# One tanh gate and one gelu a unit in the gated FFN, aggregates copied ahead of the silus in the GNN, and constants set by engines instead of transfers

### What is the reference?

```python
x = x + gnn(layernorm(x), adj)          # x [64,256,256], adj [64,256,256]
    # h = silu(rmsnorm((eps*x + adj @ x) @ W1 + b1) * w);  out = h @ W2 + b2      W1 [256,1024]
x = x + ffn(layernorm(x))               # 16384 rows, FFN 1024, P = 8
    # t = max_d(x[d] + Wt[f,d]) + bt                     (tropical product)
    # cvx = max_p(t*sl_cvx + of_cvx);  ccv = min_p(t*sl_ccv + of_ccv)
    # trop = s*cvx + (1-s)*ccv,  s = sigmoid(alpha)
    # classical = gelu(x @ Wc + bc);  g = sigmoid(x @ Wg + bg)
    # out = (g*trop + (1-g)*classical) @ Wd + bd
```

### Which lines change?

Prepare: the fills of `vx` and `ax` with one and of `awt` and `vwt` with nought, which were transfers issued from ScalarE's queue, become four activations and four memsets. The selection patterns move from prepare to SyncE's queue in the first GNN step. The coefficients and the gate's bias get a factor of 0.5.

GNN: TensorE forms the next aggregates after the second projected tile, not after the third. ScalarE copies them before its first silu, not after its fourth.

Tropical: GpSimd's second load of rows is issued after the first feature instead of at the start.

FFN: the gate becomes a tanh of half the argument, as sigmoid(z) = (1 + tanh(z/2))/2, and each unit reads one gelu (always from slot 1) and one gate (always from slot 0). VectorE's three closing operations become two: x - gelu/2, then (tanh + 1) times that. The sum of cvx and ccv is now a transfer with accumulation that GpSimd issues, and so is the addition of the bias bd, which TensorE did with a product of the identity; `ccv` has two buffers. Pieces carry their whole offsets, so two tensor-tensor folds become scalar-tensor-tensor ones.

```diff
@@ -190,22 +191,12 @@
             @block.scalar
             def _(act):
-                one, nought = (io["sel"][0, k:k + 1, :].partition_broadcast(HALF - SEL) for k in range(2))
-                for x, row, last in ((s.vx, one, 0), (s.ax, one, 0), (s.awt, nought, PARTS), (s.vwt, nought, PARTS)):
-                    for p0 in (SEL, HALF + SEL):
-                        flat = x[p0 + last:p0 + HALF - SEL]
-                        flat = flat.rearrange("p a b -> p (a b)") if last == 0 else \
-                            flat.rearrange("p a b g f -> p (a b g f)")
-                        flat = flat.rearrange("p (r f) -> p r f", f=P)
-                        act.dma_start(flat, row[last:].to_broadcast(list(flat.shape))).then_inc(const_in, 16)
-                for n in range(2):
-                    for g in range(2):
-                        for p0 in (0, HALF):
-                            act.dma_start(s.awt[p0:p0 + SEL, n, :, g], io["sel"]).then_inc(const_in, 16)
-                            for k in range(2):
-                                act.dma_start(s.vwt[p0 + k:p0 + SEL:2, n, :, g], io["sel"][k::2, k::2])\
-                                    .then_inc(const_in, 16)
+                act.wait_ge(one_done, 1)
+                for x in (s.vx, s.ax):
+                    for p0 in (PAD, HALF + PAD):
+                        act.activation(x[p0:p0 + PAD].rearrange("p a b -> p (a b)"),
+                                       one[p0:p0 + PAD].to_broadcast([PAD, D // UNIT * BANK]), ACT.Identity)\
+                            .then_inc(const_set, 1)
                 act.wait_ge(turned, 1)
                 act.activation(part[:, 0], psw[:], ACT.Identity).then_inc(part_done, 1)
                 act.wait_ge(rest_done, 1)
@@ -217,6 +208,10 @@
             @block.vector
             def _(dve):
+                dve.memset(one[:], 1.0).then_inc(one_done, 1)
+                for w in (s.awt, s.vwt):
+                    for p0 in (PAD, HALF + PAD):
+                        dve.memset(w[p0:p0 + PAD], 0.0).then_inc(const_set, 1)
                 dve.wait_ge(ldw, 48)
                 dve.wait_ge(w_done, 1)
                 for f in range(FT):
...
                 for n in range(4):
                     for f in range(FT):
-                        dve.tensor_scalar(s.coef[:, n, f], s.coef[:, n, f], sig[:, n // 2, f:f + 1], None,
-                                          ALU.mult).then_inc(coef_done, 1)
+                        dve.tensor_scalar(s.coef[:, n, f], s.coef[:, n, f], sig[:, n // 2, f:f + 1], 0.5,
+                                          ALU.mult, ALU.mult).then_inc(coef_done, 1)
+                dve.tensor_scalar(s.bg[:], s.bg[:], 0.5, None, ALU.mult).then_inc(coef_done, 1)
 def stage_gnn(s):
...
@@ -342,6 +339,18 @@
                         sp.wait_ge(xn_done, (i + 1) * TT)
                         sp.wait_ge(xb_done, i + 1)
                         load_x(i + 2, par)
+                    if is0(i):
+                        picks()
+                def picks():
+                    for n in range(2):
+                        for g in range(2):
+                            for p0 in (0, HALF):
+                                sp.dma_start(s.awt[p0:p0 + SEL, n, :, g], io["sel"]).then_inc(pick_in, 16)
+                                for k in range(2):
+                                    sp.dma_start(s.vwt[p0 + k:p0 + SEL:2, n, :, g], io["sel"][k::2, k::2])\
+                                        .then_inc(pick_in, 16)
                 for par in range(2):
                     load_x(par, par)
...
@@ -454,11 +464,11 @@
                         project(i - 1, 1 - par, (0,))
                     squares(i)
                     if not is0(i):
-                        project(i - 1, 1 - par, range(1, TT - 1))
+                        project(i - 1, 1 - par, (1,))
                     if not last:
                         aggregate(i + 1, 1 - par)
                     if not is0(i):
-                        project(i - 1, 1 - par, (TT - 1,))
+                        project(i - 1, 1 - par, range(2, TT))
                 steps(pe, NI, step)
                 project(NI - 1, 1, range(TT))
...
@@ -504,9 +514,9 @@
                         sides(i + 1, 1 - par)
                     act.wait_ge(rs_done, i * RS_STEPS + 1)
                     act.activation(root[:], var[:], ACT.Sqrt).then_inc(root_done, 1)
+                    if not last:
+                        aggregates(i + 1, 1 - par)
                     for f in range(FT):
-                        if f == FT // 2 and not last:
-                            aggregates(i + 1, 1 - par)
                         act.wait_ge(v_done, i * 2 + f // (FT // 2) + 1)
                         act.activation(h[:, par, f], h[:, par, f], ACT.Silu, scale=s.rw[:, f:f + 1])\
                             .then_inc(silu_done, 1)
...
@@ -999,6 +1008,8 @@
                                 pool.tensor_scalar(grun[:, g], grun[:, g], BIG,
                                                    s.wt[:, half * GF + g, e + 1:e + 2], ALU.min, ALU.max)\
                                     .then_inc(g_maxed, 1)
+                        if half == 0 and d == 0:
...
@@ -1137,10 +1148,12 @@
     C0, C1 = 1, 3
-    ORDER = ("x_pair", "end_sum", "c_pair", "end_sub", "c_pair2", "end_mul", "c_merge2",
-             "x_6", "c_4", "x_chain", "c_5", "x_7", "c_6", "c_7")
+    ORDER = ("x_pair", "c_pair", "c_pair2", "c_merge2", "x_6", "c_4", "end_sub", "x_chain", "c_5", "end_mul",
+             "x_7", "c_6", "c_7")
     DV = len(ORDER)
-    ENDS = 3
+    ENDS = 2
     POS = {name: k + 1 for k, name in enumerate(ORDER)}
     FIRST = {name: ENDS + k + 1 for k, name in enumerate(x for x in ORDER if x[:4] != "end_")}
...
-        AHEAD = 4
...
@@ -1265,24 +1282,36 @@
             @block.gpsimd
             def _(pool):
-                pool.wait_ge(tables_done, 5)
+                pool.wait_ge(tables_done, 3)
                 for f in range(FT):
                     for m in range(CHAIN):
                         slope = dif[:, 0, f, m + 1:m + 2] if m < CHAIN - 1 else s.coef[:, 0, f, CHAIN:CHAIN + 1]
                         pool.tensor_scalar(diag[:, f, m], s.ident[:], slope, None, ALU.mult).then_inc(diag_done, 1)
-                def step(i, h, par):
+                def add_last(i, f):
+                    if f < FT - 1:
+                        pool.wait_ge(alu_done, done(i, f + 1, "end_mul"))
+                    elif is_last(i):
+                        pool.wait_ge(alu_done, NI * FT * DV + ENDS)
+                    else:
+                        pool.wait_ge(alu_done, done(i + 1, 0, "end_mul"))
+                    pool.dma_start(cl[:, i % 2, f], gate[:, f % GR], accum_op=ALU.add).then_inc(added[i % 2][f % 2], 16)
+                def add_bias(i):
+                    pool.wait_ge(ld_x1, i * 16 + 16)
+                    pool.dma_start(x1[:], s.bd[:].unsqueeze(1).to_broadcast([P, TT, D]), accum_op=ALU.add)\
+                        .then_inc(bias_in, 16)
+                for i in range(NI):
                     for f in range(FT):
-                        if f < FT - 1:
-                            pool.wait_ge(alu_done, done(i, f + 1, "end_mul"))
-                        elif is_last(i):
-                            pool.wait_ge(alu_done, NI * FT * DV + ENDS)
-                        else:
-                            pool.wait_ge(alu_done, done(i + 1, 0, "end_mul"))
-                        pool.dma_start(cl[:, par, f], cvx[:, f % 2], accum_op=ALU.add).then_inc(added[par][f % 2], 16)
-                for i in range(NI):
-                    step(i, i // 2, i % 2)
+                        if i > 0 or f > 0:
+                            add_last(i - (f == 0), (f - 1) % FT)
+                        pool.wait_ge(alu_done, done(i, f, "c_7"))
+                        pool.dma_start(cvx[:, f % 2], ccv[:, f % 2], accum_op=ALU.add).then_inc(summed[f % 2], 16)
+                        if f == 1 and i > 0:
+                            add_bias(i - 1)
+                add_last(NI - 1, FT - 1)
+                add_bias(NI - 1)
             @block.tensor
             def _(pe):
...
@@ -1301,11 +1330,11 @@
                 def product_ahead(i, f, par, k, banks=range(NB)):
-                    if is_last(i) and f >= FT - 2:
+                    ahead = f + 1 + k
+                    if is_last(i) and ahead >= FT:
                         return
-                    ahead = f - f % 2 + 2 + k
-                    product(i * (2 * FT) + (AHEAD + 2 * f + k), wg if f % 2 == 0 else wc, ahead % FT,
-                            par if ahead < FT else 1 - par, k, banks)
+                    product(i * (2 * FT) + (AHEAD + 2 * f + k), wc if k == 0 else wg, ahead % FT,
+                            par if ahead < FT else 1 - par, 1 - k, banks)
...
@@ -1324,16 +1353,13 @@
                     if part == 0:
                         for k in range(2):
                             pe.wait_ge(added[par][k], before * ADDS)
```

(161 more changed lines are left out.)

2 lines of the change are left out of this document (removed).

### What does the profiler show before the change?

One profiled execution on the slowest core, in us unless ns is written; L12 is line 12 of the kernel. 1 busy time (PEld: TensorE's weight loads), 2 busy tenths in 40 slices (PEclk: granted clock), 3 DMA queues, 4 the chain that ended last, 5 costly groups with the idle time before them and its releaser, 6 DMA issues. The chain is left out here.

```text
span 14648.6 us, 234529 instructions
## 1 busy us (share of the span) xinstructions
PE 10581.7 (72%) x53340; PEld 3993.9 (27%) x53340; DVE 13902.6 (95%) x12795; ACT 13558.3 (93%) x15112; POOL 11187.0 (76%) x4804
## 2 busy tenths in 40 slices
PE   5997566666666666666666666666666666999999
PEld 3665111111111111111111111111111112454555
DVE  4776899999999999999999999999999998999999
ACT  2444899999999999999999999999999999999998
POOL 1332899999999999999999999999999993000000
PEclk8997899999999999999999999999999999999999
DMA  2114888788888788888888888888888885333333
GB/s 57 46 46 163 276 279 274 269 277 276 278 273 273 271 278 275 274 273 282 276 272 273 276 276 275 273 273 277 276 272 275 273 276 193 82 79 82 83 79 76
DMA packets 1082459, 3280.08 MB, mean 224 GB/s; under 512 B 128520, under 2 KB 354576, under 8 KB 1079318
## 3 DMA queue, kind: packets, MB, share of 16 engines
q1 hardware_dynamic: 973768, 2770.29, 57.3%
q0 software_dynamic: 89216, 493.12, 10.2%
q10 hardware_dynamic: 18644, 6.12, 0.2%
HBM read 3048.44 MB, written 153.57 MB: 219 GB/s over the span
## 5 line engine op out<-in xcount | busy, mean ns | idle before, releaser
L1080 ACT ACTIVATE t_achain<-t_achain 128x976 f32<-128x976 f32 x12240 | 10737.2, 1254 | 47.2 <-PE t_achain L1024 46.9
L1104 DVE SCALAR_TENSOR_TENSOR t_vchain<-t_row,cut,t_vchain 128x992 f32<-128x992 f32 x9144 | 10682.5, 1250 | 56.2 <-DMA t_row<-dx_scratch 49.1
L1024 PE MATMUL t_achain<-ax,awt 64*128 64x464 bf16 (+1 forms) x24576 | 4770.1, 378 | 3502.9 <-ACT t_achain L1080 3156.1
L996 POOL TENSOR_TENSOR t_grun<-t_grun,t_grow 128x1600 f32<-128x1600 f32 x2040 | 7263.1, 3560 | 6.7
L1024 PE MATMUL t_vchain<-vx,vwt 64*128 64x512 bf16 (+1 forms) x18432 | 3616.5, 375 | 70.5 <-DVE t_vchain L1104 38.7
L1024 PEld LDWEIGHTS t_achain<-ax,awt 64*128 64x128 bf16 x24576 | 1179.9, 93 | 7813.8 <-ACT t_achain L1080 7747.7
L999 POOL TENSOR_SCALAR t_grun<-t_grun,wt 128x1600 f32<-128x1600 f32 x2040 | 3232.0, 1584 | 0.1
L1282 POOL DMA_DIRECT2D f_cl<-f_cvx x128 | 109.6, 856 | 2178.0 <-DVE f_cvx L1519 2157.9
L1024 PEld LDWEIGHTS t_vchain<-vx,vwt 64*128 64x128 bf16 x18432 | 910.5, 93 | 994.7 <-DVE t_vchain L1104 946.7
L1445 ACT ACTIVATE f_piece<-f_t,f_rel,coef 128x1024 f32<-128x1024 f32 x768 | 919.1, 1229 | 0.2 <-DVE f_ccv L1570 0.2
L1316 PE MATMUL f_chain<-f_t,f_diag 128*128 128x512 f32 x1536 | 789.9, 640 | 174.0 <-ACT f_chain L1458 167.9
(11 more groups left out here) (129 smaller groups left out, 6921.0 us busy)
## 6 DMA issues: line engine op xcount, KB each, us to landing
t_row<-dx_scratch SPq DMA_DIRECT2D x4608, 496.0 KB, 5.9
t_grow<-dx_scratch POOLq DMA_DIRECT2D x256, 1600.0 KB, 10.8
f_t<-t_scratch SPq DMA_DIRECT2D x128, 512.0 KB, 3.6
f_cl<-f_cvx POOLq DMA_DIRECT2D x128, 512.0 KB, 4.4
t_scratch<-t_vout SPq DMA_DIRECT2D x74, 496.0 KB, 5.4
vx<-dxs_scratch SPq DMA_DIRECT2D x576, 48.0 KB
vx<-dxs_scratch SPq DMA_DIRECT2D x576, 45.0 KB
dxs_scratch<-n_part SPq DMA_DIRECT2D x96, 256.0 KB, 3.2
```

What stands on the lines that cost most here:

```text
L996: pool.tensor_tensor(grun[:, f], old, src, ALU.add).then_inc(g_moved, 1)
L1024: mm = pe.matmul(chain[:, lo:hi], weights[p0:p0 + HALF], x[p0:p0 + HALF, 0:hi - lo], start=first, stop=True, skip_group_check=True)
L1080: act.activation(achain[g][:, 0:AW], achain[g][:, 0:AW], ACT.Relu).then_inc(a_relued, 1)
L1104: ins = dve.scalar_tensor_tensor(chain, row[:, r], cut, chain, ALU.max, ALU.max)
```

### How long did it take before?

| stretch of the profiled execution | PE busy | DVE busy | ACT busy | POOL busy | PE clock granted |
|---|---|---|---|---|---|
| whole span, 14648.6 us (its own time 14650.42 us) | 72% | 95% | 93% | 76% | 0.978 (mean) |
| GNN, 400 to 600 us | 191.18 us | 154.04 us | 84.65 us | 65.84 us | 1.00 |
| FFN, 13500 to 14000 us | 468.43 us | 473.33 us | 478.00 us | 24.82 us | 0.96 |

### What was predicted before the run?

It took ScalarE's constant transfers to delay prepare, TensorE's wait for a copy the GNN, and three 93 to 96% busy engines to bound the FFN; 50 + 50 + 109 = 209 us less gives 14,450 us, between 14,370 and 14,540.

### Faster or slower?

Run time went down by 1.7%.

The kernel takes 14415.22 us (median of four runs, 14406.69 to 14416.86), against 14657.08 us for the kernel before beside it (14655.10 to 14660.68): 242 us less, a ratio of 0.9834 with a 95% interval of 0.9817 to 0.9851.

A forecast was written before the change was run, and what follows sets the result against it.

The forecast's parts named there:

- 50 for prepare: Prepare stage: fills become four activations and four memsets under the loads, so what follows starts earlier, about 50 us less.
- 50 for the GNN: GNN: copying the aggregates ahead of the silus removes TensorE's wait before the hidden products, 1.58 us times 32 steps.
- 109 for the FFN: FFN: bias products plus a quarter of TensorE's wait for ScalarE, about 0.85 us a unit, times 128.
- what follows then starts near 55 us instead of 108: Prepare: with weights turned by 45 us and fills under the loads, the following work starts about 50 us earlier.
- the 30 estimated: Prepare: four activations of 8,192 columns take about 30 us together, estimated from 2.73 us for 3,072 columns.
- the bias products at 0.58 us a unit: FFN: TensorE loses the bias products, 33.3/57 = 0.58 us a unit, counted in full.
- a quarter of the 1.1 us a unit: FFN: part of TensorE's 1.1 us wait for ScalarE's chain relu that goes with ScalarE's 1.28 us table load.
- the 0.85 of the forecast: FFN: gain per unit, 0.58 us plus a quarter of 1.1 us, times 128 units for 109 us.
- The rule behind these terms: FFN: all three engines are 93 to 96% busy, so only what falls on all of them counts.
- the statement that TensorE is the limit in the six units of a step with down projection and ScalarE in the other two: FFN after the change: TensorE becomes the limit in six units, ScalarE in the other two.
- The way to the other side: FFN: tanh and gelu share no table, ScalarE takes 164 us more, time about 14,720 us; chance of slower 0.08.

### Why the prediction came out right in direction and range, and where its terms missed

The forecast was 14,450 us (14,370 to 14,540); 14415.22 us was measured. It gave 209 us in three terms, 50 for prepare, 50 for the GNN and 109 for the FFN. The stages gave 79.5, 64.2 and 97.4 us; norm and tropical together took 5 us more. Each term names work whose removal did give time, and each has a wrong size.

**Main cause.** Three independent gains. In the FFN 97.4 us came from three pieces of work taken off the engines that pace it: with one table load a unit put back alone (a sigmoid in every odd gate, which then has other values) the FFN takes 72.0 us more, with the bias products put back on TensorE alone 53.8, with the sum put back on VectorE alone 14.8, and with all three 99.1. TensorE sets the pace in the units in which it never waits, and there the bias product counts in full; the table load counts in the units around its two waits for ScalarE in each step of 8. In prepare 79.5 us came from ScalarE no longer issuing the constants: its first split copy starts at 30.23 us instead of 109.75, which is 79.5 us. In the GNN 64.2 us came from the aggregates being copied ahead of the silus: with that order alone undone it takes 63.3 us more.

**Prepare: right cause, size 50 instead of 79.5.** The step that failed was "what follows then starts near 55 us instead of 108". It kept the turning of the weights at 45 us as in the trace before; where the 10 us from 45 to 55 lie it doesn't say. The fills took 28.2 us, near the 30 estimated, and ran from 2.03 us on, under the loads; the weights were turned by 24 us, so the split waited only for the fills, to 30.23 us. The turning at 45 us had itself been an effect of the work removed: before, VectorE waited until 33.97 us for bt, 4 KB that took 32.0 us from issue to landing while ScalarE's queue issued the fills, and 5.5 us without them. The issue of another load of 4 KB on SyncE's queue took 29.29 us beside the fills and 2.19 without. That the fills caused this is read from these two traces; no run put them back alone. With the 24 pattern transfers alone put back on ScalarE's queue, behind the memsets, prepare took 32.5 us more and bt still landed in 5.3 us.

**GNN: right cause, size 50 instead of 64.2.** The forecast divided the 23.7 us of wait in 300 to 800 us of the trace by 15 steps and took 1.58 us a step. The 456 products in that window are 14.25 steps of 32, and it holds 14 waits of 1.69 us, the size that stands in the trace's timeline. TensorE's ends are modelled, and where nothing is waited for the next product is shown starting 0.17 us before the end of the last (158.38 + 7.07 against 165.28), so the real pause was 1.86 us. The step fell from 34.69 to 32.73 us, 1.96 us, about 60 us in 31 steps. The first step gave most of the rest: there TensorE waited 7.65 us for ScalarE's copy before, and the distance of VectorE's reciprocals from that step to the next fell from 36.41 to 30.57 us. With the old order alone put back the wait was there again, 25.4 us in 500.

**FFN: sum near (109 instead of 97.4), terms off.** The forecast took the bias products at 0.58 us a unit and, for the table load, a quarter of the 1.1 us a unit that TensorE waited for ScalarE. The price of the bias products was too high: it was their busy time, in which a record of 0.379 us reaches beyond the start of the next. In the timeline before 16 weight loads of the down projection take 3.43 us, so a record costs 0.214 us and a product of two records 0.43 us; putting 128 products back cost 53.8 us, 0.42 us each. The share of the table load was too low: 72.0 us, or 0.56 us a unit where 0.28 was taken. The 1.1 us is a mean of 14 waits of 4.51 us in 57 units, two a step of 8 units, and behind each the next four products take up to 3.78 us instead of 1.88. With the table load back there were 22 waits in 1,000 us instead of 14, and the granted clock was 0.95 instead of 0.97. Singly the three pieces make 1.10 us a unit (0.42, 0.56 and 0.12) and together 0.77, so the 0.85 of the forecast came near by luck: a price too high, one too low, and no overlap subtracted. (A unit took 1,000/57 = 17.5 us, not 17.6; nothing hangs on it.)

The rule behind these terms, that only what falls on all three busy engines counts, didn't hold: each piece put back alone cost something. What held is the statement that TensorE is the limit in the six units of a step with down projection and ScalarE in the other two. It was so before the change already, with unit 1 slowed by the wait ahead of it and unit 6, when it has fewer products, bound by ScalarE once the table load is back (15.90 to 16.73 us). That VectorE's removed operation would be worth little by itself held: 14.8 of 156 us.

**The way to the other side**, that tanh and gelu don't share a table and each unit then has two loads, didn't occur: 1,000 us of the FFN hold no ACT_TABLE_LOAD. With a sigmoid in every odd gate 57 of them are back in the same time. The Trainium skill, page "ScalarE: Activation LUTs", section "Table sets: the hidden batching unit", says that tables are loaded as named sets and not by function, and lists tanh beside exp and beside sigmoid. The traces agree with the first and show that tanh runs beside gelu without a load too. For a load the same page of the Trainium skill ("What ACT_TABLE_LOAD costs") gives about 1283 ns and a further drain of about 1380 ns. The first is the mean here. No gap for the second stands in the timeline before, and here the measurement decides: a piece ends at 13501.34 us, the load runs from 13501.36 for 1.28 us, and the gate starts at 13502.66.

**Given back.** The tropical stage took 10800.8 us before and 10807.9 after, and 10803.5 to 10806.8 in the six kernels with one part put back, which all keep the later second load of rows on GpSimd. That this load costs a few us is possible but open; norm varied from 228.8 to 236.6 us without a change to its code.

### What carries over to other kernels?

When three engines are each 93 to 96% busy and hand work to one another, look at how many waits make up a mean wait and where they stand, and price a removed operation by the units in which its engine sets the pace. Here ScalarE's loads were worth 44% of their length, TensorE's products nearly all of the distance between their starts, VectorE's operation 9%. Count with a wait what TensorE's lower clock costs behind it. Gains of such parallel limits don't add (140.6 us singly, 99.1 together). Before a stage's new start is read off the old trace, ask whether the arrivals in it were themselves delayed by the transfers that the change removes. Price matmuls by the distance between their starts, and count the steps in a window by its instructions.

### What did the runs show of the hardware that was not expected?

- The time of a transfer in issue varies with the transfers issued ahead of it and beside it: the same 24 pattern transfers were 39 us in issue on ScalarE's queue behind the eight fills and beside SyncE's delayed loads (69.07 to 108.43 us), and 19 us without them (14.21 to 33.24 us).
- Behind a wait of 4.51 us four chain products took 3.78 us instead of 1.88, so TensorE's wait cost more than its own length; the granted clock of the 11 us around one was 0.80.
- Tanh and gelu alternate without a table load; sigmoid and gelu cost one load of 1283 ns at every switch.
- An accumulating transfer of 512 KB between buffers of the core landed in 6.5 us (median) for the sum of cvx and ccv and in 4.4 us for the addition to the gelu. With the transfers of the sum and of the bias beside it, the load of t went from 3.6 to 4.2 us, and the DMA share in the FFN from 0.32 to 0.56, with only 11.2 us in 1,000 of wait for the sum.
